# First batch's inputs first, context keys in two pieces, and the second layer's context keys made later

**Profile.** How to read it: one execution, slowest core, us unless ns; L and a number is a source line. 1 busy time by engine, 2 the same in 40 slices (tenths; PEclk the granted TensorE clock), 3 DMA queues, 4 the chain that set the end, 5 groups by cost and what they waited for, 6 DMA issues and landing times. The chain is left out here.

```text
span 1434.7 us, 22584 instructions
## 1 busy us (share of the span) xinstructions
PE 1220.8 (85%) x6991; PEld 696.1 (49%) x6991; DVE 838.3 (58%) x2567; ACT 507.7 (35%) x1000; POOL 348.2 (24%) x540
## 2 busy tenths in 40 slices
PE   5179999999996799999999996678786539999993
PEld 4046666666664344444444442344443316666662
DVE  2266666766662666667766654455665535555554
ACT  2025555555564223322332321333333213333331
POOL 2323233332300000000000001333554542222221
PEclk9989999999998799999999998676667659999997
DMA  7976544545412994000000000111111011111114
GB/s 184 219 213 164 113 103 101 122 95 124 96 43 64 284 275 185 1 1 0 0 1 0 0 0 6 46 31 40 46 44 44 32 43 43 41 41 43 43 41 187
DMA packets 118160, 113.29 MB, mean 79 GB/s; under 512 B 14960, under 2 KB 109936, under 8 KB 115552
## 3 DMA queue, kind: packets, MB, share of 16 engines
q1 hardware_dynamic: 113728, 102.80, 28.8%
q0 software_dynamic: 4320, 9.12, 1.9%
HBM read 49.72 MB, written 54.69 MB: 73 GB/s over the span
## 5 line engine op out<-in xcount | busy, mean ns | idle before, releaser
L880 ACT ACTIVATE region<-bank 128x512 f32<-128x512 f32 x136 | 81.2, 597 | 238.1 <-PE bank L1648 238.0
L846 ACT ACTIVATE region<-bank 128x512 f32<-128x512 f32 x256 | 139.2, 596 | 61.6 <-PE bank L1515 61.1
L1224 DVE TENSOR_TENSOR region<-region,bank 128x512 f32<-128x512 f32 x136 | 93.4, 687 | 112.8 <-PE bank L1651 100.1
L1660 PE MATMUL bank<-region 128*128 128x512 f32 x272 | 140.6, 598 | 5.9 <-DVE region L1232 3.5
L1648 PE MATMUL bank<-region 128*128 128x512 f32 x272 | 140.9, 600 | 0.8 <-ACT region L871 0.8
L1651 PE MATMUL bank<-region 128*128 128x512 f32 x272 | 139.8, 595 | 0.0
L686 POOL TENSOR_SCALAR var_e<-mv 128x2 f32<-128x2 f32 (+1 forms) x40 | 9.0, 225 | 510.1 <-DVE mv L1009 510.1
L1054 DVE TENSOR_REDUCE nmax<-bank 128x2 f32<-128x512 f32 x128 | 88.0, 688 | 54.9 <-PE bank L1488 54.4
L776 POOL DMA_INDIRECT y_dram<-region,meta_i x71 | 68.1, 959 | 180.2 <-ACT region L967 176.9
L1417 DVE COPY region<-bank 128x512 f32<-128x512 f32 x71 | 49.1, 691 | 81.7 <-PE bank L1820 81.7
L1229 DVE TENSOR_TENSOR region<-region,bank 128x512 f32<-128x512 f32 x128 | 88.0, 688 | 13.0
(11 more groups left out here) (263 smaller groups left out, 2429.9 us busy)
## 6 DMA issues: line engine op xcount, KB each, us to landing
xs_dram<-yu SPq DMA_DIRECT2D x1, 17884.0 KB, 70.8
region<-own_q_scr SPq DMA_DIRECT2D x16, 768.0 KB, 6.0
region<-kc_scr SPq DMA_DIRECT2D x2, 3072.0 KB, 50.7
own_q_scr<-q_parts SPq DMA_DIRECT2D x32, 192.0 KB, 2.8
region<-own_k_scr SPq DMA_DIRECT2D x32, 192.0 KB, 5.7
region<-q_parts SPq DMA_DIRECT2D x96, 64.0 KB, 2.5
region<-xs_dram SPq DMA_DIRECT2D x71, 68.0 KB, 1.8
own_q_scr<-q_parts SPq DMA_DIRECT2D x32, 128.0 KB, 2.8
```

What stands on the lines that cost most here:

```text
L846: act.activation(PR_OWN[u % 4][:, i, :], tr_ps[i][:, :], ACT.Exp, scale=SCALE).then_inc(O.probs[i], 1)
L880: act.activation(hid_s[:, slot, :], gate_ps[slot][:, :], ACT.Silu).then_inc(f.s_ready, 1)
L1224: dve.tensor_tensor(hid_t[:, slot, :], hid_s[:, slot, :], up_ps[slot][:, :], ALU.mult)\
L1660: pe.matmul(y_ps[:, :], w_down, hid_h[:, 1 - slot, :], start=(u == 1), stop=(u == units))\
```

**Starting point.**

- time, median of 3 (lowest, highest): 1436.99 us (1432.48, 1437.62)
- the profiled execution's own time: 1436.79 us
- its span in the trace: 1434.7 us
- TensorE busy: 1220.8 us, 85%
- VectorE busy: 838.3 us, 58%
- ScalarE busy: 507.7 us, 35%
- GpSimd busy: 348.2 us, 24%
- TensorE busy in 0 to 72 us: 28.1 us
- DMA: 113.29 MB, mean 79 GB/s
- granted TensorE clock, mean: 0.907

**Computes.**

```python
def _L0_xattn_ref(x, cross_input, ...):
    q, k, v = _heads(x @ Wq + bq), _heads(x @ Wk + bk), _heads(x @ Wv + bv)
    att = jnp.einsum('bhqd,bhkd->bhqk', q, k) * scale          # causal mask, softmax
    y = jnp.einsum('bhqk,bhkd->bhqd', jax.nn.softmax(att, axis=-1), v)
    qc = _heads(x @ Wcq + bcq)
    kc = _heads(cross_input @ Wck + bck)                       # context keys
    vc = _heads(cross_input @ Wcv + bcv)                       # context values
    attc = jnp.einsum('bhqd,bhkd->bhqk', qc, kc) * scale
    y = y + jnp.einsum('bhqk,bhkd->bhqd', jax.nn.softmax(attc, axis=-1), vc)
    return y @ Wp + bp

x = x + _L0_xattn_ref(_layernorm(x), ctx_512, ...)
x = x + _L0_ffn_ref(_layernorm(x), ...)
x = x + _L1_xattn_ref(_layernorm(x), ctx_512, ...)             # keys and values of ctx_512 again
x = x + _L1_ffn_ref(_layernorm(x), ...)
```

**Change tried.** The context, its weights and the first batch's x are loaded first; ScalarE issues four of the small loads itself. The context keys of batches 0 to 3 and of batches 4 to 15 are cut, written and read as two pieces (`KC_CUTS`). The context values of layer 0 are made after batch 0's first projections. Layer 1's context keys and values are made between the first attention layer and the dense experts, where GpSimd cuts the keys. Waits are renumbered to match. The core of the diff:

```diff
-CONSTS = 16 * 18
+EARLY = 16 * 4
+CONSTS = 16 * 13
 SET_UP = 13
+KC_FLAT = 10
+KC_CUTS = [(0, 4), (4, B)]
...
         def _(sp):
-            n = 0
-            for dst, name in ((identf[:, :], "c_identf"), (identb[:, :], "c_identb"), (keep[:, :], "c_keep"),
-                              (mask_nat[:, :, :], "c_mask_nat"), (mask_tr[:, :, :], "c_mask_tr"),
-                              (lower[:, :, :], "c_lower"), (sel0[:, :, :], "c_sel0"), (tri[:, :], "c_tri"), (ones[:, :], "c_ones"), (route_c[:, :], "c_route"),
-                              (bias_in[:, 0:6], "biases"), (w_att[0][:, :, :], "w_att0"),
-                              (w_att[1][:, :, :], "w_att1"), (w_ctx[:, :, :, :], "w_ctx"),
+            sp.dma_start(ctx_t[0:CC, :], t["ctx"]).then_inc(ctx_in, 16)
+            sp.dma_start(w_ctx[:, :, :, :], t["w_ctx"]).then_inc(ctx_in, 16)
+            sp.dma_start(X[:, 0:2, :], t["x"][:, 0:2, :]).then_inc(x0_in, 16)
+            for dst, name in ((identb[:, :], "c_identb"), (mask_nat[:, :, :], "c_mask_nat"), (mask_tr[:, :, :], "c_mask_tr")):
+                sp.dma_start(dst, t[name]).then_inc(consts_in, 16)
+            sp.dma_start(X[:, 2:NT, :], t["x"][:, 2:NT, :]).then_inc(x_in, 16)
+            for dst, name in ((lower[:, :, :], "c_lower"), (sel0[:, :, :], "c_sel0"), (tri[:, :], "c_tri"), (ones[:, :], "c_ones"),
+                              (route_c[:, :], "c_route"), (w_att[1][:, :, :], "w_att1"),
                               (w_router0[:, :], "w_router0"), (w_router1[:, :], "w_router1")):
                 sp.dma_start(dst, t[name]).then_inc(consts_in, 16)
             sp.dma_start(bp_row[:, :], t["bp"].partition_broadcast(P)).then_inc(consts_in, 16)
             sp.dma_start(router_bias[:, :], t["router_bias"].partition_broadcast(P)).then_inc(consts_in, 16)
-            sp.dma_start(ctx_t[0:CC, :], t["ctx"]).then_inc(ctx_in, 16)
-            sp.dma_start(X[:, :, :], t["x"]).then_inc(x_in, 16)
...
-            def by_head(scr, s):
-
-                return scr.rearrange("(s r d) (j n) -> s (d j) r n", s=2, d=D, j=NJ)[s]
-
-            sp.wait_ge(kc_cut, 1)
-            for s in range(2):
-                rows = by_head(kc_scr[0], s)
-                for lo, hi, k in ((0, 3, 3), (3, 5, 2), (5, 6, 1)):
-                    sp.dma_start(rows[:, lo:hi, :], kc_parts[64 * s:64 * s + 64, 0:k, :]).then_inc(kc_written, 16)
-            sp.wait_ge(kc_written, 96)
-            sp.dma_start(KC[0:SROWS, :, :].rearrange("p j n -> p (j n)"), kc_scr[0]).then_inc(kc_in, 16)
+            def key_piece(i):
+
+                lo, hi = (2 * TC * x for x in KC_CUTS[i])
+                sp.wait_ge(kc_written, 96 * (i + 1))
+                sp.dma_start(KC[0:SROWS, :, lo:hi], kc_scr[0].rearrange("r (j n) -> r j n", j=NJ)[:, :, lo:hi]).then_inc(kc_in, 16)
...
                         sp.wait_ge(O.kz_tails, 32)
+                        key_piece(0)
                     elif s == 2:
...
-                if s == 1:
+                if s == 0:
                     sp.wait_ge(kc_cut, 2)
-                    rows = kc_scr[1].rearrange("(r q) (j n) -> (q j) r n", r=SLOTS, j=NJ)
-                    for lo, hi, k in ((0, 3, 3), (3, 5, 2), (5, 6, 1)):
-                        sp.dma_start(rows[:, lo:hi, :], kc_parts[:, 0:k, :]).then_inc(kc_written, 16)
+                    lo, hi = (2 * TC * x for x in KC_CUTS[1])
+                    for h in range(2):
+                        rows = by_head(kc_scr[0], h)
+                        for a, z, k in ((0, 3, 3), (3, 5, 2), (5, 6, 1)):
+                            sp.dma_start(rows[:, a:z, lo:hi], kc_parts[64 * h:64 * h + 64, 0:k, lo:hi]).then_inc(kc_written, 16)
+                    key_piece(1)
...
-            sp.wait_ge(kc_written, 144)
+            sp.wait_ge(kc_cut, 3)
+            rows = kc_scr[1].rearrange("(r q) (j n) -> (q j) r n", r=SLOTS, j=NJ)
+            for lo, hi, k in ((0, 3, 3), (3, 5, 2), (5, 6, 1)):
+                sp.dma_start(rows[:, lo:hi, :], kc_parts[:, 0:k, :]).then_inc(kc_written, 16)
+            sp.wait_ge(kc_written, 240)
             sp.dma_start(KC[0:SROWS, :, :].rearrange("p j n -> p (j n)"), kc_scr[1]).then_inc(kc_in, 16)
+            sp.wait_ge(vc_full, 8)
             sp.dma_start(w_gu_s, t["w_gu1"]).then_inc(w1_in, 16)
...
-            for k in range(2):
-                pool.memset(KZ_F[k], 0.0).then_inc(O.kz_zeroed, 1)
...
                     pool.wait_ge(kc_cut, 2)
+                    pool.wait_ge(consts_in, CONSTS)
+                    pool.wait_ge(x_in, 16)
                     pool.memset(KZ_F[2], 0.0).then_inc(O.last_zeroed, 1)
                 if alive(s - 1):
                     at_least(pool, O.pv_done, NJ * (s - 2))
-                    pool.wait_ge(vc_free, 8)
+                    pool.wait_ge(vc_free, 4)
                     spread_values(0, s - 1, (s - 1) % 2, O)
                 if alive(s - 3):
...
             pool.memset(yu[:, :], 0.0).then_inc(S.yu_zeroed, 1)
             pool.wait_ge(S.yu_zeroed, 1)
-            with pool.Fori(0, NCH) as c:
+            rsqrt(F, 0, CT)
+            pool.wait_ge(kc_flat, KC_FLAT)
+            pool.tensor_copy(kc_parts[:, 0, :], kc_f).then_inc(kc_chain, 1)
+            pool.wait_ge(kc_chain, 7)
+            pool.tensor_tensor(kc_r, kc_f, kc_parts[:, 0, :], ALU.subtract).then_inc(kc_chain, 1)
+            pool.wait_ge(kc_chain, 8)
+            pool.tensor_copy(kc_parts[:, 1, :], kc_r).then_inc(kc_chain, 1)
+            pool.wait_ge(kc_chain, 9)
+            pool.tensor_tensor(kc_parts[:, 2, :], kc_r, kc_parts[:, 1, :], ALU.subtract).then_inc(kc_cut, 1)
+            with pool.Fori(1, NCH) as c:
                 rsqrt(F, c, CT)
+            pool.wait_ge(vc_free, 8)
             pool.wait_ge(F.misc_free, F_USES)
             for s in range(CTX_FIRST, CTX_LAST + 1):
...
         @block.scalar
         def _(act):
-            act.wait_ge(consts_in, CONSTS)
+            for dst, name in ((identf[:, :], "c_identf"), (w_att[0][:, :, :], "w_att0"), (bias_in[:, 0:6], "biases"),
+                              (keep[:, :], "c_keep")):
+                act.dma_start(dst, t[name]).then_inc(early_in, 16)
+            act.wait_ge(early_in, EARLY)
             act.wait_ge(bias_done, 4)
-            for l in range(2):
-                act.wait_ge(kc_full, l + 1)
-                if l == 1:
-                    act.wait_ge(kc_cut, 1)
+            def flat_keys(l, h, lo, hi):
+
+                o = kc_f[:, 1024 * h:1024 * h + 1024].rearrange("p (b s t) -> p b s t", s=2, t=TC)
                 for s in range(2):
-                    for h in range(2):
-                        bias = bias_kz[:, 1, s:s + 1] if l == 0 else 0.0
-                        o = kc_f[:, 1024 * h:1024 * h + 1024].rearrange("p (b s t) -> p b s t", s=2, t=TC)
-                        act.activation(o[:, :, s, :], nat_ps[h][:, :].rearrange("p (b t) -> p b t", t=TC), ACT.Identity, bias=bias,
-                                       scale=keep[:, s:s + 1]).then_inc(kc_flat, 1)
+                    bias = bias_kz[:, 1, s:s + 1] if l == 0 else 0.0
+                    act.activation(o[:, lo:hi, s, :], nat_ps[h][:, :].rearrange("p (b t) -> p b t", t=TC)[:, lo:hi, :],
+                                   ACT.Identity, bias=bias, scale=keep[:, s:s + 1]).then_inc(kc_flat, 1)
+
+            def take_values(l):
+
                 for r in range(4):
                     act.wait_ge(vc_full, 4 * l + r + 1)
                     act.activation(VC[l][:, 4 * r:4 * r + 4, :].rearrange("p b c -> p (b c)"),
...
...
                 e, b = own_shared(s, k, "a")
                 if e and e[0] not in "YO" or e == "YT":
                     own_evacuate(e, b)
+                if (s, k) == (0, 0):
+
+                    act.wait_ge(kc_cut, 1)
+                    lo, hi = (2 * TC * x for x in KC_CUTS[0])
+                    for h in range(2):
+                        rows = by_head(kc_scr[0], h)
+                        for a, z, parts in ((0, 3, 3), (3, 5, 2), (5, 6, 1)):
+                            act.dma_start(rows[:, a:z, lo:hi], kc_parts[64 * h:64 * h + 64, 0:parts, lo:hi]).then_inc(kc_written, 16)
+                    take_values(0)
                 b, u = own_trans(s, k)
                 if alive(b):
                     n = NJ * b + u
                     at_least(act, O.pv_done, n - 3)
                     if n == 2:
-                        act.wait_ge(kc_written, 144)
...
                 act.activation(yt_f, y_ps[:, :], ACT.Copy).then_inc(f.yt_ready, 1)
+            act.wait_ge(kc_full, 2)
+            flat_keys(1, 0, 0, 8)
+            flat_keys(1, 1, 0, 8)
             act.wait_ge(f.wt_zeroed, 1)
-            for i, what in enumerate(("XT", "R", "W")):
+            for i, what in enumerate(("XT", "R")):
                 prepare(what, 0, 0, i)
+            take_values(1)
+            prepare("W", 0, 0, 2)
             chunks(act, chunk)
...
         @block.vector
         def _(dve):
-            dve.wait_ge(consts_in, CONSTS)
+            for k in range(2):
```

(81 more changed lines are left out.)

**Forecast.** The prediction took TensorE to bound the kernel except at its start and between stages. From 1436.99 us it took 14 us for batch 1 and 2 us for batch 2, and added 2 us for evictions: 1423 us, range 1408 to 1434.

**Effect.** The kernel now needs 0.7% less time.

| | before | after |
|---|---|---|
| time, median of 7 runs each (lowest, highest) | 1436.83 us (1432.48, 1440.0) | 1426.26 us (1421.57, 1430.01) |
| ratio, 95% interval | | 0.993 (0.9907 to 0.9954) |
| the profiled execution's own time / its span | 1436.79 / 1434.7 us | 1426.84 / 1424.8 us |

The kernel is faster by 10.6 us. Five starts of operations, read from both traces, divide the span into stages. They are the last write of x by the first attention, the first expert product, the first and the last batch of products of the second attention, and the end.

A forecast was written before the change was run, and what follows sets the result against it.

The forecast's parts named there:

- Batch 0's scores at 44 us: First attention's start: batch 0's 35.4 us chain from transposition to scores begins near 11 us instead of 36.73.
- Batch 1's scores at 75 us: First attention's start: batch 1's scores at 75 us against 89.08, keeping 14 us of batch 0's 28 us.
- the same bytes stand ahead of batch 1 and move at about the same rate: SyncE's queue before batch 1's loads: unchanged bytes at about the same rate, only starting some 10 us sooner.
- 2 us more from the later batches: First attention at batch 2: 2 us more gained, with layer 2's key writes gone.
- Values and keys of the second layer fit in idle time: Between attention and experts: layer 2's keys, values and cuts fill idle time; values (7.1 us) fit TensorE's 10.12 us wait.
- A charge of 2 us for that stretch: Between attention and experts: 2 us lost to the keys' evictions ahead of the router's inputs.
- a risk to the second chunk: Part of the 1442 us counter-case: GpSimd's cut, some 14 us, delays VectorE's second-chunk chain by 5 us; no separate chance.

**Why the prediction was right in its sum, and where it missed.**

The change made the kernel 10.6 us faster: 1426.26 us against 1436.83 us, ratio 0.993 (0.9907 to 0.9954). The forecast was 1423 us, with 1408 to 1434 as its range. The main cause is the start of the first attention: its end moved from 456.8 to 437.7 us, 19.1 us earlier. The routing ahead of the dense experts gave back 6.9 us, 6.5 of them because GpSimd now cuts the second layer's keys there and holds VectorE up.

- **Batch 0's scores at 44 us.** They came at 42.38 us, against 72.14 us before. The chain that the forecast followed, from context to transposition to cut, write and read, was the right one. With the constants loaded ahead of the context again, the scores came 5.2 us later and the kernel took 1432.06 us, which is not clearly faster than before (ratio 0.9987, 0.996 to 1.0014). How much of the early chain comes from making the second layer's context keys and values later was not tried alone; in the kernel before, TensorE worked on them from 25.20 to 36.0 us, ahead of batch 0's first transposition.
- **Batch 1's scores at 75 us, so that only half of the early start is kept.** They came at 71.68 us, after TensorE had waited 14.52 us, and 17.4 us were kept where 14 were forecast. Right in kind: the second piece of the context keys stands ahead of batch 1's queries in SyncE's order. When it was moved behind them, batch 1's scores started at 59.5 us, but a load of 48 KB was then stuck behind it and TensorE waited 15.01 us for that; attention ended no earlier (439.4 us against 437.7).
- **The reason given, that the same bytes stand ahead of batch 1 and move at about the same rate.** The bytes were the same: 16.91 MB had moved by batch 1's scores, against 16.95 MB before. The rate was not, with 236 against 190 GB/s, and the bytes do not set the time. With nearly all context keys in the first piece, 16.56 MB had moved, but batch 1's scores came at 83.60 us and the kernel took 1438.29 us, no faster than the one before (ratio 1.0027, 0.9998 to 1.0055). What counts is that batch 0's scores run while the larger piece moves. So the split is needed for the gain, and so is the new order of loads: with either one left out, no clear gain was measured.
- **2 us more from the later batches.** From batch 1's scores to attention's end the gain grew from 17.4 to 19.1 us. That the second layer's key writes had gone from there, which was the reason given, was not tried; and attention's end moved by 2.4 us between three traces with this same start, so the size is no proof of it.
- **Values and keys of the second layer fit in idle time.** They do. With GpSimd's cut of the second layer's keys done on 8 of its 2048 columns, and keys, evictions and values left in, the stretch between attention and the first expert product took 20.8 us, 0.4 us more than before.
- **A charge of 2 us for that stretch.** This was the mis-sized term: the stretch took 27.2 us against 20.3 us, so 6.9 us. The forecast looked for a delay in ScalarE's evictions. It named GpSimd's cut only as a risk to the second chunk, while the cut's last three operations run at 446.5 to 456.7 us, beside the first routing, which is VectorE's work alone. An operation of 0.23 us took 3.38 us there, one of 0.29 us took 0.99 us, and one of 0.19 us took 2.78 us. With the cut on 8 columns all three were back and the kernel took 1417.87 us.

The two misses at the start (3 us too little) and in the stretch (4.9 us too little charged) nearly cancel. That the sum came closer than its terms is in part luck. The rest, 1.6 us in the second attention, is within that stage's scatter of 225.3 to 234.7 us.

**What to carry to other kernels.**

When a start is made shorter by loading less ahead of the first work, look at the second item too: what was put off stands in some queue ahead of it, and moving it again only chooses which load waits. Before idle time of an engine is filled with another's work, ask which engine works alone in that time. GpSimd sat idle there for 16.4 us in the kernel before, but its long operations on SBUF held the very engine that everyone was waiting for. Read stages and not only totals. When the cut was moved beside the first expert products, the total of 1421.7 us was the forecast one, but the experts took 8.1 us longer: the hold was moved and not hidden.

**What the runs showed of the hardware.**

VectorE's operations were not slowed in proportion while GpSimd worked; some stood still until GpSimd's operation had ended, and others weren't touched. Held were a 128x128 tensor_scalar (3.38 us instead of 0.23) and tensor_tensor operations with both inputs in SBUF (2.78 us instead of 0.19, and 0.99 instead of 0.29 beside a cast). Not held, with GpSimd busy beside them, were the reciprocal (0.95 us, beside a cast), MAX8 (1.19 us for 16) and a product that reads one input from PSUM (0.69 us while a subtraction of 4.06 us ran, in the kernel with the cut beside the first expert products). It goes the other way round too: at the start of the after kernel GpSimd's subtraction of 128x512 took 2.54 us beside VectorE's cut of 1536 columns, where the same one took 1.15 us alone:

```profile
17.58 0.96 DVE L1036 CAST region<-region 128x1536 bf16<-128x1536 f32 x1
18.57 2.04 DVE L1038 TENSOR_TENSOR region<-region 128x1536 bf16<-128x1536 f32 x1
19.08 2.54 POOL L702 TENSOR_TENSOR rest<-qf,q_parts 128x512 f32<-128x512 f32 x1
...
33.78 1.15 POOL L702 TENSOR_TENSOR rest<-qf,q_parts 128x512 f32<-128x512 f32 x1
```

The Trainium skill, page "SBUF — State Buffer", section "Who interferes with whom", states that VectorE and GpSimd share one pair of SBUF ports, held for a whole instruction by whichever issued first: a VectorE instruction with two SBUF inputs contends with a GpSimd instruction that reads SBUF, and tensor_scalar can do so in its two-port mode. This case's traces agree, by the 3.38 and 2.78 us above that end within 0.1 us of GpSimd's subtractions, and by the 0.69 us of the product with one input in PSUM.

The granted clock was low for a while near the start of both kernels. In the after kernel its mean is 0.69 between 72 and 92 us, behind a wait of TensorE of 14.52 us, and 1.00 from 92 to 116 us. In the kernel before, behind a longer wait of 20.02 us, it is still 1.00 between 72 and 92 us and 0.74 from 92 to 112 us. So a wait alone does not tell where the clock is low. The same start also scatters: attention ended at 437.7 us in the after kernel's trace and at 435.4 and 435.3 us in those of two variants with an unchanged start, where the mean granted clock of 72 to 92 us was 0.82 and 0.81 and batch 1 had started at the same time within 0.3 us.

```profile
72.00:92.00 20.00, 19.42 (x127) 12.76 (x125) 14.02 (x37) 7.47 (x16) 4.73 (x10) 0.69 0.49 112
92.00:116.00 24.00, 20.83 (x210) 14.00 (x209) 15.07 (x44) 12.66 (x26) 8.37 (x14) 1.00 0.67 174
```

These are two stretches of the after kernel: window, us, then busy us (and count) of PE, PEld, DVE, ACT and POOL, the granted clock, the DMA share and GB/s.
